# Gate logits put together by GpSimd inside the attention loop of a linear-attention and mixture-of-experts kernel

## Chip, cores and metric

One core of a Trainium2 chip. The metric is the device time of one execution in microseconds (us); less is better. The kernel has one launch, 26,000 instructions, and uses the five engines TensorE (PE), VectorE (DVE), ScalarE (ACT), GpSimd (POOL) and SyncE (SP, which only starts transfers).

## What is computed

The input x is 8 images of 4096 tokens of 512 channels, float32. The reference, cut to what matters:

```python
x = x + attn(layernorm(x), wq, wk, wv, wo)   # D = 64: Q = x wq', K = x wk', V = x wv'
    # energy = K' V ; context = Q energy * sqrt(3/D) ; out = context wo'   (linear attention, no softmax)
x = x + ffn(layernorm(x), gate_w, experts)   # 8 experts of 512 x 512
    # gates = sinkhorn(x gate_w), 8 rounds: clip at 1e-6, divide by the sum over tokens, then over experts
    # each expert takes its 512 largest gates of an image; only values over 0.5 count ("hard")
    # out[token] = routed x @ experts[e] * gate value; where several experts took a token, the last one stays
```

## The kernel before

**Attention loop.** 4096 tokens are 32 tiles of 128 tokens, two tiles are a pair, 16 pairs (`PB`) an image, 128 pairs (`NPAIR`) in all. Step s of the loop projects pair s and attends pair m = s - 18 (`LAG`), whose image's energy is complete by then. For each pair VectorE makes the statistics three steps ahead (`x_stats`, `x_moments`, L782, L787); GpSimd normalises (`normalise`, L397 to L411: variance L402, negated mean L403, power -1/2 L404, two tiles L409, and a standard deviation `sd0` L411) into a ring of four tiles `y0`; TensorE transposes a tile (L1244); ScalarE copies it to float16 (L565) and VectorE makes the rest (L792); TensorE projects (L1258 to L1260), the gate's columns with it; VectorE adds the attention output to x (L803), and ScalarE sums the squares (`square`, L572). ScalarE copies the gate's columns of each step to the buffer `lg` (L590). All engines run through their own queue in order and meet through semaphores. At the first step after an image VectorE and TensorE also make that image's energy product (`g_step`), which makes this step longer.

**Logits.** After the last pair VectorE puts together the gate logits of all 8 images, 256 tiles of 8 experts, 2048 columns: variance (L881, L882), the input's part times `sd0` (L884), plus the attention's part (L889 to L891), times one over the standard deviation (ScalarE's square root L626, then L894 and L895), scaled and clipped twice, in expert order (`G2`, L896) and in token order (`G`, L906), and sums of `G2` over the tiles (L901).

**Sinkhorn rounds.** Eight rounds, each in two halves of four images. TensorE sums `part` over partitions (L1354), VectorE inverts (L914), GpSimd multiplies (L465), VectorE sums rows and inverts (L920, L926), GpSimd multiplies (L474), VectorE sums over tiles (L901). TensorE and ScalarE use the time between for splitting the experts' weights into two float16 parts: ScalarE makes the high part (`expert_high`, L630), TensorE the rest in 4 chunks per expert (L1348, L1349), ScalarE copies it (L635). SyncE loads the experts after the last square; the second four wait for chunks of the first four. In round r TensorE does chunk 0 of expert r between the sums of the two halves and chunks 1 to 3 after the second.

**After it** come a search of 30 steps for each expert's threshold, lists of the routed tokens, and a loop over some 100 tiles of gathered rows, ordered by expert, in which TensorE is the busiest engine.

Of the kernel before, what the change touches and what calls it, by code (L numbers as in the profile page):

```python
# [3 lines left out]
def linear_attention_moe_kernel(nc, x, wq, wk, wv, wo, gate_w, experts, out):  # L4
# [18 lines left out]
    P = 128  # L23
# [3 lines left out]
    CH = E // P  # L27
# [31 lines left out]
    with ctx:  # L59
        def sb(name, shape, dt):  # L60
            return ctx.enter_context(nc.sbuf_tensor(name, shape, dt))
# [4 lines left out]
        def sem(name):  # L66
            return ctx.enter_context(nc.semaphore(name))
# [192 lines left out]
        s_sd = sem("deviations_done")  # L260
        s_part = sem("parts_of_sum_done")
        s_sink = [sem(f"sinkhorn_half{h}_steps") for h in range(2)]
        s_sum = sem("sum_done")
# [58 lines left out]
        def step(r, i, h):  # L322

            return 1 - h + 5 * r + i

        def by_tile(a):
# [51 lines left out]
        def _(pool):  # L378
# [66 lines left out]
            for q, m in enumerate((mask_a, mask_b)):  # L445
# [6 lines left out]
                               pattern=[[-1, P]], channel_multiplier=1).then_inc(s_const2, 1)  # L452

            for q in range(NPAIR):
                normalise(q)


# [3 lines left out]
            def times_inverse_sums(r, h):  # L461

                e, _, c = halves[h]
                pool.wait_ge(s_sink[h], step(r, 1, h))
                nc.gpsimd.tensor_tensor(work_a[:, e].rearrange("p (b t j) -> p b t j", b=HB, j=X),  # L465
                                        gates[:, e].rearrange("p (b t j) -> p b t j", b=HB, j=X),
                                        inv[:, c].rearrange("p (b j) -> p b j", b=HB).unsqueeze(2).to_broadcast([P, HB, TB, X]),
                                        ALU.mult).then_inc(s_sink[h], 1)

            def times_inverse_rows(r, h):  # L470

                e, k, _ = halves[h]
                pool.wait_ge(s_sink[h], step(r, 4, h))
                nc.gpsimd.tensor_tensor(work_a[:, e].rearrange("p (b j t) -> p b j t", b=HB, j=X),  # L474
                                        work_b[:, e].rearrange("p (b j t) -> p b j t", b=HB, j=X),
                                        row_r[:, k].rearrange("p (b t) -> p b t", b=HB).unsqueeze(2).to_broadcast([P, HB, X, TB]),
                                        ALU.mult).then_inc(s_sink[h], 1)
# [8 lines left out]

            pool.wait_ge(s_el, X * CH)
            pool.wait_ge(s_gc, 4)
# [58 lines left out]
        def _(act):  # L547
# [84 lines left out]
            def expert_rest(j):  # L632
                for c in range(CH):
# [5 lines left out]
            for j in range(X):  # L639
                expert_rest(j)  # L640
                if j + 2 < X:
                    expert_high(j + 2)


# [36 lines left out]
            copy_signs(3)  # L681

            act.wait_ge(s_etp, 1)
# [76 lines left out]
        def _(dve):  # L760
# [108 lines left out]

            G2 = Bw  # L870

# [3 lines left out]
            def by_pair(a):  # L875
                return a.rearrange("p (s i) -> p s i", i=2)

            mean_o = lgp[:, LAG:LAG + NPAIR, X:LW:LW // 2 + X]
            dve.wait_ge(s_sq, K)
            dve.wait_ge(s_lg, NPAIR + LAG)  # L880
            chain(V.scalar_tensor_tensor(by_pair(var1), mean_o, (SQ * SLOG) ** -2, mean_o, ALU.mult, ALU.mult))  # L881
            V.scalar_tensor_tensor(var1, ssq1[:, :], 1.0 / E, var1, ALU.mult, ALU.subtract).then_inc(s_var1, 1)  # L882
            dve.wait_ge(s_sd, NPAIR)
            chain(V.tensor_tensor(A.rearrange("p (s i j) -> p s i j", i=2, j=X),  # L884
                                  lgp[:, 0:NPAIR, NA2:NA2 + 2 * X].rearrange("p s (i j) -> p s i j", i=2),
                                  by_pair(sd0[:, :]).unsqueeze(3).to_broadcast([P, NPAIR, 2, X]), ALU.mult))
            for i in range(2):
                a_i = A.rearrange("p (s i j) -> p s i j", i=2, j=X)[:, :, i]
                f = i * (NA2 + 2 * X)  # L889
                ins = V.scalar_tensor_tensor(a_i, lgp[:, LAG:LAG + NPAIR, f:f + X], SGATE / (SQ * SLOG), a_i,  # L890
                                             ALU.mult, ALU.add)  # L891
            chain(ins)
            dve.wait_ge(s_sd1, 1)
            chain(V.reciprocal(r1[:, :], var1))  # L894
            chain(V.tensor_tensor(tiles(A), tiles(A), rows_(r1[:, :]), ALU.mult))  # L895
            chain(V.tensor_scalar(by_expert(G2), A.rearrange("p (b t j) -> p b j t", b=B, j=X), 1.0 / SGATE, CLIP_EPS,  # L896
                                  ALU.mult, ALU.max))
            def expert_sums(a, h):
# [4 lines left out]

            for h in range(2):
                expert_sums(G2, h)
            V.tensor_scalar(G, A, 1.0 / SGATE, CLIP_EPS, ALU.mult, ALU.max).then_inc(s_sink[0], 1)  # L906
            dve.wait_ge(s_sink[0], 1)
# [8 lines left out]
            def row_sums(r, h):  # L916

                e, k, _ = halves[h]
                dve.wait_ge(s_sink[h], step(r, 2, h))
                V.tensor_reduce(row[:, k], A[:, e].rearrange("p (k j) -> p k j", j=X), AX.X, ALU.add).then_inc(s_sink[h], 1)  # L920

# [8 lines left out]
            for r in range(ROUNDS):  # L930
                for h in range(2):
                    row_sums(r, h)
                    reciprocal_of_rows(r, h)
                if r + 1 < ROUNDS:
                    for h in range(2):
                        dve.wait_ge(s_sink[h], step(r, 5, h))
                        expert_sums(A, h)
# [3 lines left out]
            chain(V.tensor_tensor(tiles(G), tiles(A), rows_(row_r[:, :]), ALU.mult))  # L941
            V.engine_nop().then_inc(s_gates, 1)
# [267 lines left out]
        def _(pe):  # L1210
# [128 lines left out]

            def expert_rest(j, chunks):  # L1340

                pe.wait_ge(s_eh, j + 1)
                pe.wait_ge(s_ex[j % 4], 16 * (j // 4 + 1))
                for c in chunks:
# [12 lines left out]

# [53 lines left out]
            pe.wait_ge(s_cmp, 1)  # L1411
            nc.tensor.matmul(bank[7][0:1, 0:TABLE], first_w[0:WX, :], et_c[0:WX, :], start=True, stop=True).then_inc(s_etp, 1)

# [92 lines left out]
```

## Time and profile before

| | us |
|---|---|
| median of 3 runs | 1161.38 (1160.86 to 1163.12) |
| the profiled execution | 1162.19 |
| its span in the profile | 1160.4 |
| busy in the span: TensorE, VectorE, ScalarE, GpSimd | 967.4, 991.0, 728.1, 653.4 |

The profile is one execution. Its span leaves out 1.8 us at the ends. The stretches are: attention loop until about 592 us (from 564 only attending and adding), logits until 608, rounds until 681, search until 763, lists until 850, row loop until the end.

### The profile page before, as it was taken

Reading aid. Unit: us, or ns where it says so; the run is one execution under the profiler, and the core shown is the slowest. Engines: PE = TensorE matmul, PEld = TensorE weight load, DVE = VectorE, ACT = ScalarE, POOL = GpSimd, SP = SyncE. Lnnn points to the kernel's source line nnn. Section 1 sums busy time; section 2 is a strip of 40 time slices with the busy share of each in tenths; the row PEclk is TensorE's granted clock in tenths of the full one; section 3 lists DMA queues with packets and bytes.
Section 4 is the critical chain, followed back from the end, with each engine's and each line's share of the span. In section 5 each row is a group of like instructions: output and inputs, shape, how many; then the busy total and the mean of one; then the engine's idle time right before and its main releaser. Section 6 shows DMA issues by size and latency. Waiting matters only on the chain.

```text
span 1160.4 us, 25952 instructions
## 1 busy us (share of the span) xinstructions
PE 967.4 (83%) x7780; PEld 708.7 (61%) x7781; DVE 991.0 (85%) x2168; ACT 728.1 (63%) x1832; POOL 653.4 (56%) x1103
## 2 busy tenths in 40 slices
PE   7999999999999999999837652212769999999994
PEld 6988888888888888888512221112635555555552
DVE  5999999999999999999787777797967777777773
ACT  3557777777777777777864445513746565565652
POOL 7876666566565666656019961000056666676664
PEclk9999999999999999999977865555979999999998
DMA  5546767777677777776583100000045555455541
GB/s 173 161 135 230 255 224 250 232 245 252 229 246 234 247 242 238 246 231 232 209 320 109 36 1 0 0 0 0 1 125 168 170 165 167 158 173 171 167 150 41
DMA packets 59321, 192.42 MB, mean 166 GB/s; under 512 B 10462, under 2 KB 10462, under 8 KB 59232
## 3 DMA queue, kind: packets, MB, share of 16 engines
q1 hardware_dynamic: 42912, 143.30, 36.9%
q0 software_dynamic: 16320, 47.98, 12.8%
q8 instruction: 51, 0.84, 0.3%
q14 instruction: 38, 0.31, 0.1%
HBM read 103.43 MB, written 93.32 MB: 170 GB/s over the span
## 4 chain that ended last, share of the span: by engine, by line
DVE 46%; PE 26%; issue 12%; POOL 10%; ACT 3%; DMA 1%; POOLq 1%; SPq 0%; DVEq 0%; ACTq 0%
DVE y_pair L792 10%; DVE stats L782 10%; DVE big L803 10%; DVE qkv L796 4%; POOL big L509 3%; POOL work_a L465 2%; POOL work_a L474 2%; PE bank L1451 2%; PE q_banks L1473 2%; PE q_banks L1475 2%; PE q_banks L1474 2%; PE bank L1475 2%; PE bank L1473 2%; PE bank L1474 2%; PE bank L1244 2%
## 5 line engine op out<-in xcount | busy, mean ns | idle before, releaser
L1258 PE MATMUL q_banks<-w_hi,y_pair 128*128 128x200 f16 x1024 | 258.8, 253 | 4.6 <-DVE g_lo L816 4.0
L1259 PE MATMUL q_banks<-w_lo,y_pair 128*128 128x200 f16 x1024 | 258.1, 252 | 0.0
L1260 PE MATMUL q_banks<-w_hi,y_pair 128*128 128x200 f16 x1024 | 258.1, 252 | 0.0
L572 ACT ACTIVATE squares<-big,mvx 128x512 f16<-128x512 f32 x256 | 186.2, 729 | 65.6 <-DVE big L803 65.6
L509 POOL DMA_INDIRECT big<-out_dram,idx_g x104 | 106.6, 1025 | 174.9 <-ACT idx_g L704 141.9
L409 POOL TENSOR_SCALAR y<-big,nm,rs 128x512 f32<-128x512 f32 x256 | 194.6, 767 | 14.0
L565 ACT ACTIVATE y_pair<-bank 128x512 f16<-128x512 f32 x256 | 152.8, 597 | 65.5 <-PE bank L1244 65.5
L792 DVE TENSOR_TENSOR y_pair<-bank,y_pair 128x512 f16<-128x512 f32 x256 | 174.4, 681 | 10.4 <-ACT y_pair L565 10.3
L782 DVE BATCH_NORM_STATS2 stats<-big 128x6 f32<-128x512 f32 x256 | 174.5, 683 | 0.0
L1244 PE MATMUL bank<-ident,y 128*128 128x128 f32 x1024 | 155.0, 275 | 1.6 <-POOL y L409 1.3
L1244 PEld LDWEIGHTS bank<-ident,y 128*128 128x128 f32 x1024 | 126.1, 141 | 46.9 <-POOL y L409 3.2
L500 POOL DMA_INDIRECT out_dram<-big,idx_s x100 | 102.1, 1021 | 71.5 <-issue 70.5
L710 ACT ACTIVATE y_pair<-bank 128x512 f16<-128x512 f32 x98 | 58.5, 597 | 114.7 <-PE bank L1451 114.5
L1258 PEld LDWEIGHTS q_banks<-w_hi,y_pair 128*128 128x128 f16 x1024 | 100.4, 98 | 19.6 <-DVE y_pair L792 12.7
L402 POOL TENSOR_SCALAR vpx<-mvx 128x2 f32<-128x2 f32 x128 | 24.5, 191 | 150.6 <-DVE mvx L787 149.7
L1259 PEld LDWEIGHTS q_banks<-w_lo,y_pair 128*128 128x128 f16 x1024 | 100.7, 98 | 0.6
L1260 PEld LDWEIGHTS q_banks<-w_hi,y_pair 128*128 128x128 f16 x1024 | 100.8, 98 | 0.1
L404 POOL TENSOR_TENSOR rs<-vpx,mhalf 128x2 f32<-128x2 f32 x128 | 90.6, 707 | 10.6
L803 DVE SCALAR_TENSOR_TENSOR big<-bank,big 128x512 f32<-128x512 f32 x128 | 86.5, 676 | 7.4 <-PE bank L1282 7.4
L803 DVE SCALAR_TENSOR_TENSOR big<-q_banks,big 128x512 f32<-128x512 f32 x128 | 85.0, 664 | 3.5 <-PE q_banks L1282 2.7
L721 ACT ACTIVATE y<-big,nmr,rstd 128x512 f32<-128x512 f32 x99 | 79.7, 805 | 0.0
L1159 DVE BATCH_NORM_STATS2 stats<-big 128x6 f32<-128x512 f32 x100 | 68.5, 685 | 6.4 <-DMA big<-out_dram,idx_g 3.3
(273 smaller groups left out, 2425.0 us busy)
## 6 DMA issues: line engine op xcount, KB each, us to landing
big<-in_L_attn_x_dram SPq DMA_DIRECT2D x128, 512.0 KB, 4.4
out_dram<-big SPq DMA_DIRECT2D x128, 512.0 KB, 2.9
big<-in_L_ffn_experts_dram SPq DMA_DIRECT2D x8, 1024.0 KB, 5.3
big<-out_dram,idx_g POOLq DMA_INDIRECT x104, 3.4
out_dram<-big,idx_s POOLq DMA_INDIRECT x100, 2.8
big<-in_L_attn_wo_dram SPq DMA_DIRECT2D x2, 128.0 KB, 2.7
big<-in_L_attn_wq_dram SPq DMA_DIRECT2D x1, 128.0 KB, 2.7
big<-in_L_attn_wk_dram SPq DMA_DIRECT2D x1, 128.0 KB, 2.8
```

What stands on the lines that cost most here:

```text
L409: nc.gpsimd.tensor_scalar(y0[:, k % 4], xr[:, q % RING, i], m[:, i:i + 1], r[:, i:i + 1], ALU.add, ALU.mult).then_inc(s_y, 1)
L500: pool.indirect_dma_start(rows, bass.IndirectOffsetOnAxis(ap=idx_s[:, i:i + 1], axis=0), yo[:, i], None, bounds_check=B * N - 1, oob_is_er ...
L509: pool.indirect_dma_start(xg[:, j], None, rows, bass.IndirectOffsetOnAxis(ap=idx_g[:, j:j + 1], axis=0), bounds_check=B * N - 1, oob_is_er ...
L565: nc.scalar.activation(y_hi[:, k % 4], p_xT[i][:, :], ACT.Copy).then_inc(s_hi, 1)
L572: nc.scalar.activation(squares[:, k % 4], xr[:, m % RING, i], ACT.Square, bias=mvx[:, k, 0:1], scale=-1.0, accum_out=ssq1[:, k:k + 1]).the ...
L782: nc.vector.bn_stats(stats[:, q % 2, i], xr[:, q % RING, i]).then_inc(s_bn, 1)
L792: nc.vector.tensor_tensor(y_lo[:, k % 4], p_xT[i][:, :], y_hi[:, k % 4], ALU.subtract).then_inc(s_lo, 1)
L803: nc.vector.scalar_tensor_tensor(xr[:, m % RING, i], p_out[i][:, :], 1.0 / SQ, xr[:, m % RING, i], ALU.mult, ALU.add).then_inc(s_x1, 1)
L1244: ins = nc.tensor.transpose(p_xT[i][:, c * P:(c + 1) * P], y0[:, k % 4, c * P:(c + 1) * P], ident[:, :])
L1258: nc.tensor.matmul(o, y_hi[:, k % 4, f], w_hi[:, c, w], start=c == 0, stop=False)
L1259: nc.tensor.matmul(o, y_hi[:, k % 4, f], w_lo[:, c, w], start=False, stop=False)
L1260: ins = nc.tensor.matmul(o, y_lo[:, k % 4, f], w_hi[:, c, w], start=False, stop=c == CH - 1)
```

## The change

GpSimd gets a generator `assemble(b)` that puts together the logits of image b in pieces. From the 37th pair on, every `normalise` is followed by one piece; a new image begins every 16 pairs; after the last pair the rest of image 5 and the whole of image 6 follow. One over the deviation comes from the power -1/2 in pieces of 6, 6, 5, 5, 5 and 5 columns. The sum over tiles is a tree of additions. VectorE does only image 7, with ScalarE's square root on 32 columns. The expert-ordered gates now lie in `work_a`, and the rounds' products in `work_b`. TensorE does one chunk in round 0, then one and three per round that belong one round earlier, four after the second sum of the last round, and the last two chunks before the sums that follow the search; ScalarE's copies follow.

```diff
+            def assemble(b):
+                m, k, e = b * PB, slice(b * TB, (b + 1) * TB), slice(b * TB * X, (b + 1) * TB * X)
+                pool.wait_ge(s_sq, (b + 1) * TB)
+                pool.wait_ge(s_lg, m + PB + LAG)
+                link(G.tensor_tensor(by_pair2(sq_o[:, :]), mean_out(m, PB), mean_out(m, PB), ALU.mult))
+                link(G.tensor_scalar(var_p[:, :], ssq1[:, k], (SQ * SLOG) ** 2 / E, None, ALU.mult))
+                link(G.tensor_tensor(var_p[:, :], var_p[:, :], sq_o[:, :], ALU.subtract))
+                link(G.tensor_scalar(var_p[:, :], var_p[:, :], (SQ * SLOG) ** -2, LN_EPS, ALU.mult, ALU.add))
+                yield
+                for f, t in ((0, 6), (6, 12), (12, 17), (17, 22), (22, 27), (27, 32)):
+                    link(G.tensor_tensor(r1[:, b * TB + f:b * TB + t], var_p[:, f:t],
+                                         mhalf[:, 0:1].to_broadcast([P, t - f]), ALU.pow))
+                    yield
+                for i in range(2):
+                    link(G.tensor_scalar(by_pair3(lg_2[:, :])[:, :, i], logits_out(m, PB, i), SGATE / (SQ * SLOG), None, ALU.mult))
+                yield
+                link(G.tensor_tensor(by_pair3(lg_1[:, :]), logits_in(m, PB),
+                                     by_pair2(sd0[:, k]).unsqueeze(3).to_broadcast([P, PB, 2, X]), ALU.mult))
+                yield
+                link(G.tensor_tensor(lg_1[:, :], lg_1[:, :], lg_2[:, :], ALU.add))
+                yield
+                link(G.tensor_tensor(lg_1 by tile, lg_1 by tile, r1[:, k].unsqueeze(2).to_broadcast([P, TB, X]), ALU.mult))
+                yield
+                link(G.tensor_scalar(gates[:, e], lg_1[:, :], 1.0 / SGATE, CLIP_EPS, ALU.mult, ALU.max))
+                yield
+                link(G.tensor_scalar(g2, lg_1 by expert, 1.0 / SGATE, CLIP_EPS, ALU.mult, ALU.max))
+                yield
+                link(add halves of g2: 128 columns)
+                link(64 columns)
+                yield
+                link(32 columns)
+                link(16 columns)
+                link(8 columns, into part)
+                G.engine_nop().then_inc(s_asm, 1)
+            START = 2 * PB + 5
+            work = None
             for q in range(NPAIR):
                 normalise(q)
+                if q >= START and (q - START) % PB == 0:
+                    work = assemble((q - START) // PB)
+                if work:
+                    next(work, None)
+            for _ in work:
+                pass
+            for _ in assemble(B - 2):
+                pass
...
-            pool.wait_ge(s_el, X * CH)
+            pool.wait_ge(s_el, (X - 1) * CH)
...
-            nc.scalar.activation(var1, var1, ACT.Sqrt, bias=eps_1[:, :]).then_inc(s_sd1, 1)
+            nc.scalar.activation(var1[:, 0:TB], var1[:, 0:TB], ACT.Sqrt, bias=eps_1[:, :]).then_inc(s_sd1, 1)
...
-            G2 = Bw
+            G2, S = A, Bw
...
+            dve.wait_ge(s_asm, B - 1)
+            V.tensor_reduce(part[:, (B - 1) * X:BX], G2[:, e_l].rearrange("p (j t) -> p j t", j=X), AX.X,
+                            ALU.add).then_inc(s_part, 2)
+            V.tensor_scalar(G[:, e_l], A_l, 1.0 / SGATE, CLIP_EPS, ALU.mult, ALU.max).then_inc(s_sink[0], 1)
...
-                    expert_rest(r, range(h, 1 + h * (CH - 1)))
+                    n = CH * (r - 1) + 1 + h if r else 0
+                    expert_rest(range(n, n + (h if r == 0 else 1 if h == 0 else CH if r + 1 == ROUNDS else CH - 1)))
...
             nc.tensor.transpose(bank[5][:, 0:BX], spread[0:BX, :], ident[0:BX, 0:BX]).then_inc(s_tot, 1)
+            expert_rest(range(X * CH - 2, X * CH))
             pe.wait_ge(s_part, 2 * ROUNDS + 1)
```

The last lines of `assemble` are told in words here ("by tile", "by expert", and the additions of the tree).

## Rows read from the trace of the kernel before

**Rows 1.** The page: busy us of the engines (share of the span), instructions.

```profile
PE 967.4 (83%) x7780; PEld 708.7 (61%) x7781; DVE 991.0 (85%) x2168; ACT 728.1 (63%) x1832; POOL 653.4 (56%) x1103
```

**Rows 2.** Stages: stretch, its length, each engine's busy us (instructions), PEclk, DMA share, GB/s.

```profile
300.00:450.00 150.00, 147.29 (x1521) 128.12 (x1519) 147.91 (x317) 116.14 (x314) 96.59 (x207) 1.00 0.73 240
...
592.00:608.00 16.00, 2.48 (x5) 1.26 (x6) 15.33 (x12) 5.54 (x4) 1.90 (x1) 0.55 0.78 292
608.00:681.00 73.00, 52.38 (x125) 21.63 (x123) 56.74 (x62) 29.80 (x38) 70.41 (x30) 0.82 0.17 58
```

**Rows 3.** Timeline of DVE, the logits: start us, us, engine, line, operation [idle before <-releaser].

```profile
591.94 0.61 DVE L881 SCALAR_TENSOR_TENSOR y<-lg 128x256 f32<-128x256 f32 x1 [1.65 <-ACT squares L572]
...
593.00 2.29 DVE L884 TENSOR_TENSOR work_a<-lg,sd 128x2048 f32<-128x2048 f32 x1
...
602.11 2.03 DVE L896 TENSOR_SCALAR qT<-work_a 128x2048 f32<-128x2048 f32 x1
604.25 2.35 DVE L901 TENSOR_REDUCE part<-qT 128x32 f32<-128x1024 f32 x2
606.51 1.22 DVE L906 TENSOR_SCALAR gates<-work_a 128x2048 f32<-128x2048 f32 x1
607.76 0.36 DVE L914 RECIPROCAL inv<-bank 128x32 f32<-128x32 f32 x1
```

**Rows 4.** Timeline of ACT before and in the same stretch.

```profile
566.00 0.72 ACT L572 ACTIVATE squares<-big,mvx 128x512 f16<-128x512 f32 x1 [0.49 <-DVE big L803]
...
591.93 1.28 ACT L626 ACT_TABLE_LOAD   x1
593.22 0.51 ACT L626 ACTIVATE y<-y,eps 128x256 f32<-128x256 f32 x1
599.00 1.91 ACT L630 ACTIVATE big<-big 128x2048 f16<-128x2048 f32 x1 [5.27 <-DMA big<-in_L_ffn_experts_dram]
```

**Rows 5.** Timeline of POOL between the loop and the rounds.

```profile
591.98 1.92 POOL L459 IOTA squares<- 128x2048 f16 x1 [37.69 <-ACT squares L572]
608.20 4.66 POOL L465 TENSOR_TENSOR work_a<-gates,inv 128x1024 f32<-128x1024 f32 x2 [14.30 <-DVE inv L914]
```

**Rows 6.** Timelines in the rounds: DVE, PE and POOL.

```profile
617.03 0.36 DVE L914 RECIPROCAL inv<-bank 128x32 f32<-128x32 f32 x1 [0.50 <-PE bank L1354]
617.67 1.22 DVE L901 TENSOR_REDUCE part<-work_a 128x32 f32<-128x1024 f32 x1 [0.28 <-POOL work_a L474]
619.62 0.36 DVE L914 RECIPROCAL inv<-bank 128x32 f32<-128x32 f32 x1 [0.73 <-PE bank L1354]
...
608.53 2.06 PE L1348 MATMUL bank<-big,ident 128*128 128x512 f32 x2
...
639.12 2.35 POOL L465 TENSOR_TENSOR work_a<-gates,inv 128x1024 f32<-128x1024 f32 x1 [0.21 <-DVE inv L914]
```

**Rows 7.** Timeline of POOL, one period of the attention loop.

```profile
542.72 0.19 POOL L402 TENSOR_SCALAR vpx<-mvx 128x2 f32<-128x2 f32 x1 [1.16 <-DVE mvx L787]
543.31 0.71 POOL L404 TENSOR_TENSOR rs<-vpx,mhalf 128x2 f32<-128x2 f32 x1
544.13 1.52 POOL L409 TENSOR_SCALAR y<-big,nm,rs 128x512 f32<-128x512 f32 x2
545.61 0.20 POOL L411 TENSOR_TENSOR sd<-vpx,rs 128x2 f32<-128x2 f32 x1
```

**Rows 8.** Timeline of all engines: the way of that pair's first tile.

```profile
545.59 0.60 PE L1244 MATMUL bank<-ident,y 128*128 128x128 f32 x4
...
546.22 0.60 ACT L565 ACTIVATE y_pair<-bank 128x512 f16<-128x512 f32 x1 [0.25 <-PE bank L1244]
...
547.37 0.68 DVE L792 TENSOR_TENSOR y_pair<-bank,y_pair 128x512 f16<-128x512 f32 x1
```

**Rows 9.** Timeline of PE at the end of the search.

```profile
769.90 0.69 PE L1407 MATMUL bank<-part,before 128*128 128x64 f32 x2 [6.46 <-DVEq L1020]
```

More of the change, by code:

```diff
@@ L141, in linear_attention_moe_kernel @@
         sd0 = sb("sd0", [P, K], F32)
+        lg_1 = sb("lg_1", [P, TB * X], F32)
+        lg_2 = sb("lg_2", [P, TB * X], F32)
+        sq_o = sb("sq_o", [P, TB], F32)
+        var_p = sb("var_p", [P, TB], F32)
         r1 = sb("r1", [P, K], F32)
@@ L261, in linear_attention_moe_kernel @@
         s_part = sem("parts_of_sum_done")
+        s_asm = sem("batches_of_logits_assembled")
         s_sink = [sem(f"sinkhorn_half{h}_steps") for h in range(2)]
@@ L324, in step, with mean_out, logits_in, logits_out @@
             return 1 - h + 5 * r + i
+        def mean_out(m, n):
+            return lgp[:, LAG + m:LAG + m + n, X:LW:LW // 2 + X]
+        def logits_in(m, n):
+            return lgp[:, m:m + n, NA2:NA2 + 2 * X].rearrange("p s (i j) -> p s i j", i=2)
+        def logits_out(m, n, i):
+            f = i * (NA2 + 2 * X)
+            return lgp[:, LAG + m:LAG + m + n, f:f + X]
         def by_tile(a):
@@ L452, in _, with by_pair2, by_pair3 @@
                                pattern=[[-1, P]], channel_multiplier=1).then_inc(s_const2, 1)
+            G = nc.gpsimd
+            def by_pair2(a):
+                return a.rearrange("p (s i) -> p s i", i=2)
+            def by_pair3(a):
+                return a.rearrange("p (s i j) -> p s i j", i=2, j=X)
+            def assemble(b):
[19 more added lines that the diff above has]
+                yield
+                link(G.tensor_tensor(lg_1[:, :].rearrange("p (t j) -> p t j", j=X), lg_1[:, :].rearrange("p (t j) -> p t j", j=X),
+                                     r1[:, k].unsqueeze(2).to_broadcast([P, TB, X]), ALU.mult))
+                yield
+                link(G.tensor_scalar(gates[:, e], lg_1[:, :], 1.0 / SGATE, CLIP_EPS, ALU.mult, ALU.max))
+                yield
+                g2 = work_a[:, e].rearrange("p (j t) -> p j t", j=X)
+                link(G.tensor_scalar(g2, lg_1[:, :].rearrange("p (t j) -> p j t", j=X), 1.0 / SGATE, CLIP_EPS, ALU.mult, ALU.max))
+                yield
+                s = lg_2[:, 0:X * TB // 2].rearrange("p (j t) -> p j t", j=X)
+                link(G.tensor_tensor(s, g2[:, :, 0:TB // 2], g2[:, :, TB // 2:TB], ALU.add))
+                link(G.tensor_tensor(s[:, :, 0:TB // 4], s[:, :, 0:TB // 4], s[:, :, TB // 4:TB // 2], ALU.add))
+                yield
+                link(G.tensor_tensor(s[:, :, 0:TB // 8], s[:, :, 0:TB // 8], s[:, :, TB // 8:TB // 4], ALU.add))
+                link(G.tensor_tensor(s[:, :, 0:TB // 16], s[:, :, 0:TB // 16], s[:, :, TB // 16:TB // 8], ALU.add))
+                link(G.tensor_tensor(part[:, b * X:(b + 1) * X].unsqueeze(2), s[:, :, 0:1], s[:, :, 1:2], ALU.add))
+                G.engine_nop().then_inc(s_asm, 1)
@@ L464, in times_inverse_sums @@
                 pool.wait_ge(s_sink[h], step(r, 1, h))
[L465 removed]
+                nc.gpsimd.tensor_tensor(work_b[:, e].rearrange("p (b t j) -> p b t j", b=HB, j=X),
                                         gates[:, e].rearrange("p (b t j) -> p b t j", b=HB, j=X),
@@ L630, in expert_high, with expert_rest @@
                 nc.scalar.activation(e_hi[:, j], e_f[:, j % 4], ACT.Copy, scale=SX).then_inc(s_eh, 1)
-            def expert_rest(j):
-                for c in range(CH):
+            def expert_rest(j, chunks=range(CH)):
+                for c in chunks:
                     act.wait_ge(s_ep, j * CH + c + 1)
@@ L638, in _ @@
             expert_high(1)
-            for j in range(X):
+            for j in range(X - 1):
                 expert_rest(j)
@@ L642, in _ @@
                     expert_high(j + 2)
+            expert_rest(X - 1, range(2))
             act.wait_ge(s_gates, 1)
@@ L681, in _ @@
             copy_signs(3)
+            expert_rest(X - 1, range(2, CH))
             act.wait_ge(s_etp, 1)
@@ L876, in by_pair @@
                 return a.rearrange("p (s i) -> p s i", i=2)
-            mean_o = lgp[:, LAG:LAG + NPAIR, X:LW:LW // 2 + X]
+            m, k_l, e_l = (B - 1) * PB, slice((B - 1) * TB, K), slice((B - 1) * TB * X, KX)
+            A_l, v_l, r_l = S[:, e_l], var1[:, 0:TB], r1[:, k_l]
             dve.wait_ge(s_sq, K)
             dve.wait_ge(s_lg, NPAIR + LAG)
-            chain(V.scalar_tensor_tensor(by_pair(var1), mean_o, (SQ * SLOG) ** -2, mean_o, ALU.mult, ALU.mult))
-            V.scalar_tensor_tensor(var1, ssq1[:, :], 1.0 / E, var1, ALU.mult, ALU.subtract).then_inc(s_var1, 1)
+            chain(V.scalar_tensor_tensor(by_pair(v_l), mean_out(m, PB), (SQ * SLOG) ** -2, mean_out(m, PB), ALU.mult, ALU.mult))
@@ L883, in _ @@
+            V.scalar_tensor_tensor(v_l, ssq1[:, k_l], 1.0 / E, v_l, ALU.mult, ALU.subtract).then_inc(s_var1, 1)
             dve.wait_ge(s_sd, NPAIR)
-            chain(V.tensor_tensor(A.rearrange("p (s i j) -> p s i j", i=2, j=X),
-                                  lgp[:, 0:NPAIR, NA2:NA2 + 2 * X].rearrange("p s (i j) -> p s i j", i=2),
-                                  by_pair(sd0[:, :]).unsqueeze(3).to_broadcast([P, NPAIR, 2, X]), ALU.mult))
+            chain(V.tensor_tensor(A_l.rearrange("p (s i j) -> p s i j", i=2, j=X), logits_in(m, PB),
+                                  by_pair(sd0[:, k_l]).unsqueeze(3).to_broadcast([P, PB, 2, X]), ALU.mult))
@@ L887, in _ @@
             for i in range(2):
[L888 to L891, printed above, removed]
+                a_i = A_l.rearrange("p (s i j) -> p s i j", i=2, j=X)[:, :, i]
+                ins = V.scalar_tensor_tensor(a_i, logits_out(m, PB, i), SGATE / (SQ * SLOG), a_i, ALU.mult, ALU.add)
@@ L892, in _ @@
             chain(ins)
             dve.wait_ge(s_sd1, 1)
[L894 to L897, printed above, removed]
+            chain(V.reciprocal(r_l, v_l))
+            chain(V.tensor_tensor(A_l.rearrange("p (t j) -> p t j", j=X), A_l.rearrange("p (t j) -> p t j", j=X),
+                                  r_l.unsqueeze(2).to_broadcast([P, TB, X]), ALU.mult))
@@ new lines, in _ @@
+            chain(V.tensor_scalar(G2[:, e_l].rearrange("p (j t) -> p j t", j=X), A_l.rearrange("p (t j) -> p j t", j=X),
+                                  1.0 / SGATE, CLIP_EPS, ALU.mult, ALU.max))
+            dve.wait_ge(s_asm, B - 1)
+            V.tensor_reduce(part[:, (B - 1) * X:BX], G2[:, e_l].rearrange("p (j t) -> p j t", j=X), AX.X,
+                            ALU.add).then_inc(s_part, 2)
+            V.tensor_scalar(G[:, e_l], A_l, 1.0 / SGATE, CLIP_EPS, ALU.mult, ALU.max).then_inc(s_sink[0], 1)
@@ L902, in expert_sums @@
                                 a[:, e].rearrange("p (b j t) -> p b j t", b=HB, j=X), AX.X, ALU.add).then_inc(s_part, 1)
-            for h in range(2):
-                expert_sums(G2, h)
-            V.tensor_scalar(G, A, 1.0 / SGATE, CLIP_EPS, ALU.mult, ALU.max).then_inc(s_sink[0], 1)
             dve.wait_ge(s_sink[0], 1)
@@ L919, in row_sums @@
                 dve.wait_ge(s_sink[h], step(r, 2, h))
-                V.tensor_reduce(row[:, k], A[:, e].rearrange("p (k j) -> p k j", j=X), AX.X, ALU.add).then_inc(s_sink[h], 1)
+                V.tensor_reduce(row[:, k], S[:, e].rearrange("p (k j) -> p k j", j=X), AX.X, ALU.add).then_inc(s_sink[h], 1)
             def reciprocal_of_rows(r, h):
@@ L936, in _ @@
                         dve.wait_ge(s_sink[h], step(r, 5, h))
-                        expert_sums(A, h)
+                        expert_sums(S, h)
                         reciprocal_of_sums(r + 1, h)
@@ L940, in _ @@
                 dve.wait_ge(s_sink[h], step(ROUNDS - 1, 4, h))
-            chain(V.tensor_tensor(tiles(G), tiles(A), rows_(row_r[:, :]), ALU.mult))
+            chain(V.tensor_tensor(tiles(G), tiles(S), rows_(row_r[:, :]), ALU.mult))
             V.engine_nop().then_inc(s_gates, 1)
@@ L1337, in _, with expert_rest @@
                     energy_and_qT(s - 1)
[L1340 to L1344, printed above, removed]
+            def expert_rest(chunks):
+                for n in chunks:
+                    j, c = n // CH, n % CH
+                    pe.wait_ge(s_eh, j + 1)
+                    pe.wait_ge(s_ex[j % 4], 16 * (j // 4 + 1))
                     if j * CH + c >= 2:
@@ L1411, in _ @@
             pe.wait_ge(s_cmp, 1)
+            pe.wait_ge(s_el, X * CH)
             nc.tensor.matmul(bank[7][0:1, 0:TABLE], first_w[0:WX, :], et_c[0:WX, :], start=True, stop=True).then_inc(s_etp, 1)
```

4 lines of the change are left out of this document (2 added, 2 removed).

## The prediction

> **What bounds the kernel now.** I read the page first, then the busy time by stages, then the timeline of single engines where the change acts.
>
> The page and the stages [rows 1, 2] show four stretches. Up to about 564 us runs the attention loop. From 300 to 450 us the vector engine is busy 147.9 of 150 us and TensorE 147.3, while GpSimd is busy 96.6: the loop is bound by VectorE with TensorE close behind, and GpSimd is the one with room. From 592 to 608 us VectorE works alone (15.3 of 16 us; TensorE 2.5, GpSimd 1.9): that is the logits being put together, and everybody waits for it. From 608 to 681 us GpSimd is busy 70.4 of 73 us: the eight Sinkhorn rounds run at its pace. What follows (search, lists, row loop) starts when the rounds end. So a microsecond saved between 592 and 608 moves everything behind it forward; a microsecond that GpSimd adds in the loop costs nothing while it fits in its gaps, and is paid in full where it makes VectorE wait.
>
> **Part 1: VectorE does one image in place of eight.** Its chain of before is [rows 3]: L881 starts at 591.94 and GpSimd's first product starts at 608.20 [rows 5]. In these rows a VectorE instruction costs about 0.16 us plus 1.04 ns per column: 2.29 us for 2048 columns, about 1.2 (half of 2.35, a little more for the overlap) for 1024. The reciprocal on 32 columns is L914's 0.36 us. From the end of an instruction to the start of the next that waits for it pass 0.10 us (604.14, L896's end by its 2.03 us from 602.11, to 604.25). With an eighth of the columns:
>
> L881 on 32 columns: at most 0.61 - 0.23 = 0.38, at least 0.20; I take 0.30, plus 0.11, so L882 starts at 592.35. L882, by the same rule 0.20, but the next doesn't wait and starts 0.12 later: 592.47. The product of 256 columns 0.43 + 0.10: 593.00. Two sums of 128 columns, 0.29 each, overlapping by 0.07, + 0.10: 593.61. Now ScalarE's square root is needed. Its table is loaded from 591.93 to 593.21, whatever the amount of work, and the root took 0.51 us on 256 columns [rows 4], so it ends between 593.5 and 593.7: the chain and the root arrive together, and I let VectorE go on at 593.70. Reciprocal 0.36 + 0.11: 594.17. Product 0.43 + 0.11: 594.71. Scaling into expert order, 2.03 for 2048 columns before, 0.41 + 0.11: 595.23. Sum over tiles 0.43: 595.66. The gates' scaling (1.22 before, 0.29 now) now runs while TensorE sums. From the end of a tile sum to the reciprocal that waits for TensorE pass 0.73 us with TensorE slow: 617.67 + 1.22 to 619.62 [rows 6]. So the reciprocal starts at 596.39, takes 0.36, and GpSimd starts 0.08 later, at 596.83. **Gain 608.20 - 596.83 = 11.4 us**; bounds 10.9 to 11.7 from the root, L881 and the 0.50 us of a fast TensorE [rows 6]. GpSimd's iota (591.98, 1.92 us) is long over by then [rows 5]. The wait for GpSimd's seven images holds nothing back if its work ends by 595.2 (part 2).
>
> **Part 2: GpSimd's pieces in the loop.** This decides the case. A pair of tiles takes GpSimd from 542.72 to 545.81 of a period of 4.25 us, and the idle time before an L402 is 1.16 us [rows 7]. A piece follows each pair, from the 37th pair on, 16 slots per image of which 15 are used; images 0 to 5 run this way (image 5 only in part), image 6 runs after the last pair. Prices: 0.19 us for a two-column operation, a product of two operands 0.20 + 2.1 ns per column (half of 4.66 us for 1024), a scaling 0.19 + 1.1 ns per column (half of 1.52 for 512) [rows 5, 7], and 0.1 us of waiting per dependent step (L404's end at 544.02 to L409 at 544.13). Then: first piece, four operations of 32 columns, 0.98 + 0.4 = 1.4; each 256-column product or sum 0.84; two scalings of 128 columns 0.87; one of 256 columns 0.6; the tree in two pieces 1.0 and 1.05. All but the first lie under 1.16.
>
> The unknown is the power. The only row is L404: 0.71 us for two columns [rows 7]. A plain product of two columns is 0.20 (L411), so 0.51 belongs to the power, and nothing in the trace says how it goes with columns. Lower end: it is one cost per instruction, and six columns take 0.72. Upper end: it is 0.256 us per column, and six columns take 1.73, five 1.48. With s us per column, the lateness that the burst builds up is 0.2 (first piece) + 2 (4s - 0.35) + 4 (3s - 0.35) = 20s - 1.9 us, where 0.35 is 1.16 - 0.71 - 0.1. How late may GpSimd be before VectorE notices? Tile 0 is ready at 544.13 + 0.77 = 544.90 plus 0.05; TensorE transposes it at 545.59, ScalarE copies from 546.22 to 546.82, VectorE wants the copy at 547.37 [rows 8]: 0.64 + 0.50 = 1.14 us in all. So **the stall per image is 20s - 3.04 us, if positive**: nothing up to s = 0.152, 2.08 us at 0.256. Six images give 0 to 12.5 us. After the burst the pieces, all shorter than 1.16, give back 2.6 us and the empty slot 1.16, more than the 3.2 that the upper end builds up, so that images don't add up. I take the middle of the ends, s = 0.128: no stall, plus 0.1 us per image for steps that meet badly, 0.6 in all. The middle, because the only row can't be pulled to either end. If the cover is gone, the price is the formula's.
>
> The Trainium skill (GPSIMD Engine Reference, section 7, Performance pitfalls for Q7 kernels) says that a chain of dependent float operations costs 4 cycles per step and element unless several elements are unrolled. That speaks for the upper end. By that rule the sum would lose 12.5 us; the row of L404 with its single size neither bears it out nor refutes it.
>
> Image 6 after the loop: GpSimd was idle for 37.7 us before its iota at 591.98 [rows 5]. The rest of image 5 (four pieces, 3.5 us) runs from 554.3; image 6 waits for its last square, which ends at 566.7 [rows 4], and takes 8 us plus the powers' 5 to 10: at most 18, ending by 585. That is hidden, with 6 us to spare.
>
> **Part 3: expert splits a round later.** In round 0 TensorE now has one chunk, after both sums. It waits for expert 0, whose high part ScalarE makes from 599.00 to 600.91 [rows 4]; a slow chunk takes 2.06 us and a float16 product of at most 0.6 more, about 2.5 in all [rows 6], so it ends by 603.5. The next sum is wanted when GpSimd has made three products of about 2.35 us and VectorE has summed one, 596.83 + 7.05 + 1.22 = 605.1: 1.6 us of cover. If it were gone, each us late costs one. From then on each round has one chunk and three as before. GpSimd waited once for TensorE's slow sum, 0.21 us [rows 6]; another phase of the clock may make that 0 to 7 times, -0.2 to +1.5 us; I take +0.3. The last round's fourth chunk ends about 1.1 us later than before, still before VectorE's last product is over. Two chunks moved into the search's end: they take 5 us, and TensorE sat idle there for 6.46 us, up to the sum at 769.90 [rows 9]; so they are hidden with 1.4 us to spare. ScalarE and the queues have nothing else there. The exchange of two buffers in the rounds changes no shape: nothing, from both sides.
>
> **The sum.** 1162.19 (this execution) - 11.4 + 0.6 + 0.3 = 1151.7. The median of the runs is 0.8 lower, 1161.38; on it the sum is **1150.9 us**.
>
> **The rivals.**
> A power that goes by its columns (slower side). For it: L404 is 0.51 us dearer than L411 for two columns, and that it should be one cost per instruction isn't visible anywhere. Against it: nothing but the lack of a second size. At s = 0.256 it gives 1150.3 + 12.5 = 1162.8, about no change; it turns slower from s = 0.245 on together with any dearer piece. If the whole 0.71 us goes by columns (0.354 each), six take 2.12 and five 1.77: lateness 0.2 + 2 x 1.06 + 4 x 0.71 = 5.2, stall 4.0 per image, 24 us, 1174.
> A power in between, s from 0.152 to 0.24: loses 0 to 10.6 us, middle 1155.5.
> Sinkhorn rounds wait for TensorE (slow clock, late expert 0): +1.5 to 2, 1152.5. For it the 0.21 us wait [rows 6]; against it the 1.6 us of cover.
>
> **How the numbers follow.** Forecast (s under 0.152) 0.60, its own range 1149.3 to 1152.5; rounds wait 0.05; in between 0.14; linear 0.13, around 1162.8; beyond linear 0.08. A measurement of this kernel can tell 0.2% (2.3 us) from no change. Faster, below 1159.1: 0.60 + 0.05 + 0.12 = 0.77. Same: 0.02 of the in-between and 0.08 of the linear case, 0.10. Slower, above 1163.7: 0.05 of the linear case and 0.08, 0.13. The range runs from 1149.3 (gain 11.7, no waits, 0.4 of scatter) to 1163.0, which takes in the linear power, and leaves out about 0.15.
>
> **What will show it.** The mean time of the power with 128x6 and 128x5 columns: at or below 1.3 and 1.15 us, and no VectorE idle time before L792 or its successor in the loop, if I am right; 1.7 and 1.5 with about 2 us of VectorE idle per image if the rival is. The time from VectorE's first instruction on the logits to GpSimd's first product of the rounds, 4.9 us against 16.3. The rounds themselves, which should keep their length. TensorE's first sum of the search's end must still start right behind its part. The prediction is wrong if VectorE shows gaps in the loop in images 2 to 7, or if the square root's end comes after 593.8 on this clock.

## The result and the profile after

| | before | changed |
|---|---|---|
| median, us | 1161.32 (4 runs) | 1151.83 (1149.96 to 1152.39, 4 runs) |
| ratio | | 0.9911, 95% interval 0.9898 to 0.9923 |
| profiled execution: time, span | 1162.19, 1160.4 | 1149.96, 1148.2 |

The changed kernel is 9.5 us faster by the medians, within the stated range (1149.3 to 1163.0) and 0.9 us above the 1150.9 us forecast. The profiled execution happened to be the fastest of the four; a second set of runs of the same kernel, below, gives 10.9 us.

The logits on VectorE, the counterpart of [rows 3], from the timeline of the changed kernel (start us, us, engine, line, operation [idle before <-releaser]):

```profile
591.46 0.22 DVE L958 SCALAR_TENSOR_TENSOR y<-lg 128x32 f32<-128x32 f32 x1 [1.65 <-ACT squares L646]
591.78 0.19 DVE L959 SCALAR_TENSOR_TENSOR y<-ssq,y 128x32 f32<-128x32 f32 x1
591.89 0.42 DVE L961 TENSOR_TENSOR qT<-lg,sd 128x256 f32<-128x256 f32 x1
592.41 0.50 DVE L965 SCALAR_TENSOR_TENSOR qT<-lg,qT 128x128 f32<-128x128 f32 x2
593.09 0.35 DVE L968 RECIPROCAL r<-y 128x32 f32<-128x32 f32 x1 [0.19 <-ACT y L700]
593.55 0.42 DVE L969 TENSOR_TENSOR qT<-qT,r 128x256 f32<-128x256 f32 x1
594.09 0.39 DVE L971 TENSOR_SCALAR work_a<-qT 128x256 f32<-128x256 f32 x1
594.65 0.42 DVE L974 TENSOR_REDUCE part<-work_a 128x8 f32<-128x256 f32 x1 [0.17 <-DVE work_a L971]
594.99 0.28 DVE L976 TENSOR_SCALAR gates<-qT 128x256 f32<-128x256 f32 x1
595.87 0.71 DVE L990 RECIPROCAL inv<-bank 128x32 f32<-128x32 f32 x2 [0.59 <-PE bank L1431]
```

The chain has the same steps, now of 0.19 to 0.5 us each, and the part of each instruction that doesn't go by columns (0.16 us by [rows 3]) weighs about as much as the part that does. And GpSimd's timeline at the same place, the counterpart of [rows 5]:

```profile
591.50 1.92 POOL L533 IOTA squares<- 128x2048 f16 x1 [8.13 <-ACT squares L646]
596.31 4.65 POOL L539 TENSOR_TENSOR qT<-gates,inv 128x1024 f32<-128x1024 f32 x2 [2.89 <-DVE inv L990]
```

From VectorE's first instruction on the logits to GpSimd's first product of the rounds pass 596.31 - 591.46 = 4.85 us, where they were 16.26: 11.4 us gained. GpSimd's idle time before the iota fell from 37.7 us to 8.1: image 6 sits in it, and ended 8.1 us ahead of time.

What it cost in the attention loop shows in the groups of instructions of GpSimd (line, shapes, count | busy us, mean ns | idle before us):

```profile
L491 POOL TENSOR_TENSOR r<-var_p,mhalf 128x5 f32<-128x5 f32 x28 | 32.7, 1167 | 0.3
...
L491 POOL TENSOR_TENSOR r<-var_p,mhalf 128x6 f32<-128x6 f32 x14 | 18.6, 1326 | 0.2
L508 POOL TENSOR_SCALAR work_a<-lg 128x256 f32<-128x256 f32 x7 | 9.3, 1325 | 0.6
L495 POOL TENSOR_SCALAR lg<-lg 128x128 f32<-128x128 f32 x14 | 7.7, 548 | 1.2
L505 POOL TENSOR_SCALAR gates<-lg 128x256 f32<-128x256 f32 x7 | 7.6, 1081 | 0.6
...
L500 POOL TENSOR_TENSOR lg<-lg 128x256 f32<-128x256 f32 x7 | 5.1, 726 | 0.1
```

and in who waited for whom from 180 to 550 us, first in the changed kernel (engine, line, waited for: us in total, times, longest):

```profile
ACT y_pair L639 <- PE bank L1320: 46.5, 94, 1.5
...
POOL vpx L420 <- DVE mvx L863: 19.8, 15, 2.0
PEld bank L1320 <- POOL y L427: 16.0, 39, 0.6
...
DVE big L879 <- PE bank L1358: 3.7, 5, 0.7
...
DVE y_pair L868 <- ACT y_pair L639: 1.4, 5, 0.3
```

then in the kernel before:

```profile
POOL vpx L402 <- DVE mvx L787: 108.9, 84, 3.1
...
DVE big L803 <- PE bank L1282: 3.7, 5, 0.7
...
DVE y_pair L792 <- ACT y_pair L565: 1.4, 5, 0.3
```

GpSimd waited for VectorE before each of the 84 pairs of this stretch; now it does before 15, so before the other pairs it starts late. TensorE's weight loads feel it 39 times, by 0.6 us at most. VectorE's two entries are the same to 0.1 us: the engine that bounds the loop doesn't feel it.

### The profile page after: what moved, and what is told of

It is laid out like the page before. It is cut to its first block, busy times and chain, and to the rows that moved or that the text cites. A ratio compares the mean times of both kernels' runs of the same rounds, so it can differ in the third digit from the quotient of the medians.

```text
span 1148.2 us, 26217 instructions
## 1 busy us (share of the span) xinstructions
PE 966.7 (84%) x7780; PEld 706.1 (61%) x7781; DVE 978.8 (85%) x2167; ACT 727.1 (63%) x1832; POOL 757.8 (66%) x1257
## 3 DMA queue, kind: packets, MB, share of 16 engines
q0 software_dynamic: 16320, 47.98, 12.8%
## 4 chain that ended last, share of the span: by engine, by line
DVE 45%; PE 25%; issue 12%; POOL 11%; ACT 4%; POOLq 1%; DMA 1%; SPq 0%; DVEq 0%; ACTq 0%
DVE y_pair L868 10%; DVE stats L858 10%; DVE big L879 10%; DVE qkv L872 4%; POOL big L583 3%; POOL qT L548 2%; POOL qT L539 2%; PE bank L1531 2%; PE q_banks L1554 2%; PE q_banks L1553 2%; PE q_banks L1555 2%; PE bank L1555 2%; PE bank L1554 2%; PE bank L1553 2%; DVE mvx L863 2%
## 5 line engine op out<-in xcount | busy, mean ns | idle before, releaser
L427 POOL TENSOR_SCALAR y<-big,nm,rs 128x512 f32<-128x512 f32 x256 | 194.7, 768 | 14.0
L868 DVE TENSOR_TENSOR y_pair<-bank,y_pair 128x512 f16<-128x512 f32 x256 | 174.4, 681 | 9.8 <-ACT y_pair L639 9.7
L1320 PEld LDWEIGHTS bank<-ident,y 128*128 128x128 f32 x1024 | 122.7, 141 | 55.7 <-POOL y L427 19.9
L1554 PE MATMUL q_banks<-big,y_pair 128*128 x192 | 73.6, 383 | 0.0
```

The lines of the kernel that those rows point to most:

```text
L427: nc.gpsimd.tensor_scalar(y0[:, k % 4], xr[:, q % RING, i], m[:, i:i + 1], r[:, i:i + 1], ALU.add, ALU.mult).then_inc(s_y, 1)
L868: nc.vector.tensor_tensor(y_lo[:, k % 4], p_xT[i][:, :], y_hi[:, k % 4], ALU.subtract).then_inc(s_lo, 1)
L1320: ins = nc.tensor.transpose(p_xT[i][:, c * P:(c + 1) * P], y0[:, k % 4, c * P:(c + 1) * P], ident[:, :])
L1554: nc.tensor.matmul(p_out[i % 2][:, :], y_hi[:, i, f], e_lo[:, j, c], start=False, stop=False)
```

## The experiments

The runs came in two sets, each with its own runs of the kernel before beside them: median 1161.96 us in the first (`again`, `old_splits`, `splits_only`, `early_half`) and 1162.59 in the second. So gains are read from each set's own before. The changed kernel ran in the first set only; a run of the second set is compared with it by their two gains.

**The changed kernel once more**, without an edit.

> The changed kernel once more, unaltered. If the profiled execution (12.2 us under that of before) shows the change's true worth, the median gain over before is 11 to 12 us. If that execution was a lucky one, as the other three of 1151.8 to 1152.4 us suggest, the gain is 9 to 10 us, and a profile of a longer execution should show the missing 1 to 2 us in the row loop, whose length the change doesn't touch, or in the Sinkhorn rounds (expected there: 73.1 us from GpSimd's first product to VectorE's last).

Measured: 1151.05 us against 1161.96; ratio 0.9907 (0.9891 to 0.9924), 10.9 us. The profile has a span of 1149.1 us, VectorE's first instruction on the logits at 591.92, GpSimd's first product at 596.76 (4.84 later) and the last product of VectorE in the rounds at 670.0, 73.2 us on. Against before, with 591.94, 608.20 and 681.6, the three distances differ by 0.0, 11.4 and 0.2 us, and the span by 11.3. From that product to the end of the span pass 479.1 us; they were 478.8 before and in the first profile of the changed kernel. The profiles account for 11.3 and 12.2 us, as the first alternative had it; the median of 10.9 lies between the two alternatives and decides neither. What is left between 9.5 and 10.9 lies within the two intervals; no stage shows a loss beyond 0.3 us.

**Part 3 undone**: the splits in their old order.

```diff
...
-                    n = CH * (r - 1) + 1 + h if r else 0
-                    expert_rest(range(n, n + (h if r == 0 else 1 if h == 0 else CH if r + 1 == ROUNDS else CH - 1)))
+                    expert_rest(range(CH * r + h, CH * r + 1 + h * (CH - 1)))
...
-            expert_rest(range(X * CH - 2, X * CH))
```

ScalarE's copies go back to their old order with them.

> The changed kernel with part 3 undone: chunk 0 of expert r again between the two sums of round r. My theory: the second sum of round 0 then waits behind chunk 0, which waits for expert 0 (high part ready at about 600.4 us), so GpSimd's second product starts at about 604 instead of 598.7 us, 5 to 6 us later, and later chunks that wait for experts 1 and 2 may add 1 to 3 us: 5 to 9 us slower than the changed kernel. Rival: the splits' order is harmless, since GpSimd sets the pace; then it is within 1 us of the changed kernel.

Measured: 1156.38 us, ratio to before 0.9953 (0.9936 to 0.9969): 5.3 us slower than the changed kernel in the same set. The timelines of TensorE and GpSimd:

```profile
596.06 0.64 PE L1430 MATMUL bank<-part,ones 128*128 128x32 f32 x2 [6.14 <-DVE part L973]
601.53 2.08 PE L1424 MATMUL bank<-big,ident 128*128 128x512 f32 x2 [4.84 <-ACT big L704]
603.40 0.63 PE L1425 MATMUL bank<-big,nid 128*128 128x512 f16 x1
603.83 0.47 PE L1430 MATMUL bank<-part,ones 128*128 128x32 f32 x2
```

```profile
597.24 2.34 POOL L539 TENSOR_TENSOR qT<-gates,inv 128x1024 f32<-128x1024 f32 x1 [2.89 <-DVE inv L989]
604.78 2.35 POOL L539 TENSOR_TENSOR qT<-gates,inv 128x1024 f32<-128x1024 f32 x1 [5.20 <-DVE inv L989]
```

The second sum (603.83) stands in TensorE's queue behind a chunk that waits 4.84 us for expert 0. GpSimd waits 5.20 us for it. My theory holds at its lower end; behind it GpSimd waits only once more in the rounds, about 0.2 us, so experts 1 and 2 cost nothing more. Without part 3 the change would have brought about half: 5.6 us.

**Part 3 alone**, on the kernel before: the lines of the change for TensorE's and ScalarE's splits and GpSimd's wait, nothing else.

> The kernel before with part 3 alone. My theory: the splits hide in both orders, so it is within 1 us of before (about -0.5, since four chunks right before the transpositions leave TensorE at its fast clock there: 3.2 in place of 3.7 us). Rival: the order costs in the rounds or at the search's end by itself, 1 to 2 us slower than before, which would explain why the median gain was 9.5 and not 11.4 us.

Measured: 1162.01 us against 1161.96, ratio 0.9999 (0.9989 to 1.0009). By itself the order costs and brings nothing that these runs can tell, which is about 1.2 us either way; it earns its 5.3 us only where the logits end early. The faster clock that I had hoped for is in the trace (the first transposition behind the rounds takes 0.65 us, L1366, where L1362 took 1.12 before), but not in the median. The rival's 2 us are out, its 1 us just about.

**The pieces alone**: the kernel before with `assemble` and its calls, and VectorE still doing all images behind them.

```diff
             dve.wait_ge(s_lg, NPAIR + LAG)
+            dve.wait_ge(s_asm, B - 1)
```

> The kernel before with GpSimd's pieces added and nothing taken off VectorE: it still puts together all eight images, after waiting for GpSimd. What GpSimd computes is overwritten. Priced by itself is what the pieces cost the attention loop. My theory (nothing, since the lateness of a burst, 1.2 us, stays at what the chain to VectorE forgives, 1.14 us): within 1 us of before. Rival: the bursts cost 0.2 to 0.3 us an image, 1 to 2 us in all.

Measured: 1163.14 us against 1162.59, ratio 1.0004 (0.9995 to 1.0014). VectorE's waits from 180 to 550 us are again 3.7 and 1.4 us. So the pieces cost between nothing and 1.6 us, best 0.5: within my 1 us, and an upper end that reaches into the rival's. The traces don't show where 0.5 us would sit. VectorE's first instruction on the logits starts at 592.94 us here, at 591.46, 591.92 and 592.39 in the profiles of the changed kernel (twice) and of the run with the old splits, and at 591.94 and 591.98 in the two profiles without pieces: the scatter is larger than the effect.

**A power in three pieces, and in one.** These two test the formula on which the prediction's range rested.

```diff
-                for f, t in ((0, 6), (6, 12), (12, 17), (17, 22), (22, 27), (27, 32)):
+                for f, t in ((0, 11), (11, 22), (22, 32)):
```

> The changed kernel with the power in three pieces of 11, 11 and 10 columns in place of six of 6 and 5. From the measured 1.17 us for 5 and 1.33 for 6 columns, 0.155 us per column on 0.40, they take 2.1, 2.1 and 1.95 us. My theory, the prediction's formula: lateness 0.15 + 0.99 + 0.99 + 0.84 = 3.0 us, less 1.14 us that the chain forgives: 1.8 us of VectorE idle time per image, 11 us slower than the changed kernel. Rival 1: GpSimd works three steps ahead of TensorE, so the loop forgives a whole period more (4.2 us): no change. Rival 2: every excess over the gap is paid at once: 3.0 us per image, 18 us slower.

Measured: 1164.53 us against 1162.59, ratio 1.0015 (1.0006 to 1.0025). Beside the 10.9 us gain of the changed kernel that is 12.8 us lost, 2.1 per image, where 11 were expected. The powers took 2.11 and 1.95 us, as worked out. VectorE's timeline shows the stalls of one image:

```profile
248.86 0.69 DVE L868 TENSOR_TENSOR y_pair<-bank,y_pair 128x512 f16<-128x512 f32 x1 [0.90 <-ACT y_pair L639]
...
253.94 0.69 DVE L868 TENSOR_TENSOR y_pair<-bank,y_pair 128x512 f16<-128x512 f32 x1 [0.75 <-ACT y_pair L639]
```

0.90 + 0.75 = 1.65 us, and over the five bursts between 180 and 550 us this wait grew from 1.4 to 10.4 us, 1.8 per image: the formula's 1.8. Both rivals (0 and 18 us) are out. The 0.3 us per image between this and the 2.1 by the medians isn't traced; the intervals of the two runs are wide enough for it.

The same with `((0, 32),)`:

> The changed kernel with the power in one piece of 32 columns (5.4 us by the same two numbers). My theory: lateness 0.15 + 4.3 = 4.4 us, less 1.14: 3.3 us per image, 20 us slower than the changed kernel. Rival 1 (a whole period more forgiven): no change. Rival 2 (all paid): 4.4 per image, 27 us slower.

Measured: 1180.19 us against 1162.59, ratio 1.0148 (1.0131 to 1.0165); 28.5 us lost beside the changed kernel, 4.75 per image where I expected 3.3. The number is that of rival 2, but the timelines say otherwise. TensorE, ScalarE and VectorE behind the long power:

```profile
247.86 1.12 PE L1320 MATMUL bank<-ident,y 128*128 128x128 f32 x4 [3.60 <-POOL y L427]
```

```profile
249.01 0.60 ACT L639 ACTIVATE y_pair<-bank 128x512 f16<-128x512 f32 x1 [4.62 <-PE bank L1320]
```

```profile
249.64 0.69 DVE L868 TENSOR_TENSOR y_pair<-bank,y_pair 128x512 f16<-128x512 f32 x1 [3.78 <-ACT y_pair L639]
250.25 0.68 DVE L858 BATCH_NORM_STATS2 stats<-big 128x6 f32<-128x512 f32 x1
251.65 0.69 DVE L879 SCALAR_TENSOR_TENSOR big<-bank,big 128x512 f32<-128x512 f32 x1 [0.72 <-PE bank L1358]
```

and the stretches of 4 us (length, busy us of PE, PEld, DVE, ACT, POOL, granted clock, DMA share, GB/s):

```profile
240.00:244.00 4.00, 4.00 (x45) 3.54 (x43) 4.00 (x10) 3.10 (x10) 4.00 (x2) 1.00 0.81 262
244.00:248.00 4.00, 0.40 (x3) 0.15 (x2) 1.86 (x5) 0.39 (x2) 3.63 (x6) 0.97 0.80 262
248.00:252.00 4.00, 4.00 (x27) 3.40 (x28) 1.64 (x3) 1.88 (x5) 3.47 (x8) 0.60 0.02 4
252.00:256.00 4.00, 4.00 (x45) 3.60 (x43) 3.90 (x9) 3.31 (x9) 3.09 (x8) 1.00 0.70 231
```

TensorE sat idle for 3.60 us, and in the next stretch its granted clock is 0.60: mostly the lower level of 1.2 GHz. The transposition took 1.12 us in place of 0.60, which makes VectorE's first stall 3.78 in place of 3.3, and the slow products behind it cost VectorE another 0.72 us: 4.5 us in all for this image. It is no single case: from 180 to 550 us these two waits add up to 18.0 us more than in the changed kernel, over four such stalls, again 4.5 each. The lateness was paid less the chain's slack, plus the clock. In the run with three pieces TensorE's wait was 0.88 us and its clock 1.00 throughout, and there the formula fits. Rival 2 (27 us) hits the total of 28.5 by accident.

**The first half's product ahead of image 7.** The sums of images 0 to 3 are complete long before image 7, but `part`'s two increments come together at the end.

```diff
-                    pe.wait_ge(s_part, 2 * r + h + 1)
+                    pe.wait_ge(s_asm, HB) if r + h == 0 else pe.wait_ge(s_part, 2 * r + h + 1)
...
+            reciprocal_of_sums(0, 0)
             dve.wait_ge(s_sq, K)
...
-                pool.wait_ge(s_sink[h], step(r, 1, h))
+                pool.wait_ge(s_sink[h], 1 if r + h == 0 else step(r, 1, h))
```

with the iota behind the first product and the chunks one place later, three at the search's end (not shown).

> A version beyond the change: the sums, the reciprocal and GpSimd's first product of images 0 to 3 no longer wait for image 7; they run right after TensorE's last product of the attention loop (from 589.3 us), the iota behind them, and every chunk of the expert splits one place later, three at the search's end. My theory: GpSimd is the pace of the rounds and has one product of 2.35 us less behind the logits: 2.3 us faster than the changed kernel, GpSimd's first product at about 590.5 and its second still at 596.3 us. Rival: VectorE's row sums can't follow (2.2 us after image 7 for the first half), or chunk 0 now delays the first sum of round 1: gain under 1 us.

Measured: 1149.50 us against 1161.96, ratio 0.9891 (0.9874 to 0.9907): 1.55 us faster than the changed kernel in its set, less than the 2.3 expected. VectorE's timeline, then GpSimd's:

```profile
592.05 1.10 DVE L965 SCALAR_TENSOR_TENSOR y<-lg 128x32 f32<-128x32 f32 x1 [1.39 <-ACT squares L646]
```

```profile
590.75 2.34 POOL L536 TENSOR_TENSOR qT<-gates,inv 128x1024 f32<-128x1024 f32 x1 [7.30 <-DVE inv L960]
```

The product was where I wanted it. But VectorE's first instruction on the logits, 0.22 us in the changed kernel, took 1.10 and ended at 593.15, just behind the product's end at 593.09. It reads two operands from SBUF, the on-chip memory that GpSimd's product reads too. Of the 0.88 us that this cost, 0.19 came back at the square root, for which VectorE no longer waited. That is a new cause, so the next run moves the product away from it, and with it the sum and the reciprocal that it needs.

```diff
+        first_product = qT_w[:, RING * P:RING * P + KX // 2]
...
+                if s == NPAIR:
+                    sum_of_half(0, 0)
...
+                if s == NPAIR + 1:
+                    reciprocal_of_sums(0, 0)
```

> As early_half, with the first half's sum and reciprocal placed in the step after TensorE's last projection, and GpSimd's first product written to a free buffer right behind image 6, at 583 to 586 us, so that it no longer runs beside VectorE's first instruction on image 7. My theory: in early_half that instruction, which reads two operands from SBUF, took 1.10 in place of 0.22 us because GpSimd's product was reading SBUF until 593.1 us; with the product moved it takes 0.22 us again, and the kernel is 0.9 to 1.0 us faster than early_half, 2.3 us faster than the changed kernel. Rival: the 1.10 us has another cause (the order of the waits); then the instruction stays at 1.1 us and the time at early_half's.

Measured: 1148.69 us against 1162.59, ratio 0.9880 (0.9863 to 0.9896), 13.9 us. The timelines of VectorE and GpSimd:

```profile
592.32 0.21 DVE L968 SCALAR_TENSOR_TENSOR y<-lg 128x32 f32<-128x32 f32 x1 [1.66 <-ACT squares L648]
```

```profile
584.33 2.36 POOL L538 TENSOR_TENSOR qT<-gates,inv 128x1024 f32<-128x1024 f32 x1
592.36 1.92 POOL L557 IOTA squares<- 128x2048 f16 x1 [5.67 <-ACT squares L648]
```

The instruction takes 0.21 us again. It now runs beside GpSimd's iota, which reads nothing, as it did in the changed kernel (591.46 and 591.50), where it took 0.22. So it isn't a busy GpSimd as such that held it. The product's output buffer and the place of the reciprocal changed in the same edit and were not tested apart; what speaks for the product is that the 1.10 us ended 0.06 us behind it. From its start to VectorE's last product of the rounds pass 668.1 - 592.32 = 75.8 us; they were 668.4 - 592.05 = 76.4 in the run before and 670.0 - 591.92 = 78.1 in the changed kernel: 2.3 us, as expected, the length of the hidden product. Against the run before it the expected 0.9 to 1.0 us came out as 0.6 by this distance and 1.4 by the two gains. This version is the fastest measured here.

## Why the prediction was right, point by point

The range of 1149.3 to 1163.0 us took in the main rival's 1162.8, so landing in it says little. The forecast case's own range, 1149.3 to 1152.5, also holds the 1151.83, and the points below say how much of that was the mechanism and how much luck.

**VectorE's chain.** 4.85 us against 4.9 worked out. The terms: L958 0.22, where I took 0.30; the root ended early and held VectorE for 0.19 us; the tile sum waited 0.17 us that I didn't have; TensorE's two sums together put 0.80 us (595.07 to 595.87) between the tile sum and the reciprocal, where I took 0.73 from a single one. They cancel.

**The power.** Middle of the ends, s = 0.128, threshold 0.152. Measured: 0.715 us for two columns, 1.167 for five, 1.326 for six, 2.114 for eleven and 5.424 for thirty-two. That is 0.40 us plus 0.157 per column: neither end. The formula gives 20 x 0.157 - 3.04 = 0.1 us per image, 0.6 in all, against the 0.5 (0 to 1.6) of the run with the pieces alone. Taken strictly, the forecast case (s under 0.152) didn't come true: the measured s lies 0.005 us beyond its limit, at the very foot of the case in between (0.152 to 0.24, to which I had given 0.14). The price there is all but the forecast's. The signs that I named, at most 1.3 and 1.15 us for six and five columns, were missed by 0.03 and 0.02; the other sign, no new idle time of VectorE, came true. That s fell so near the limit and not at 0.2 is luck: the middle of two ends was a choice for want of a row. The power was the deciding number: with half as many pieces the gain is gone.

I had taken the rule of the Trainium skill (GPSIMD Engine Reference, section 7, Performance pitfalls for Q7 kernels), 4 cycles per element on a dependent float chain, as speaking for the upper end, my 0.256 us per column. The trace agrees with it only in that there is a cost per column, 0.157 us; 0.2 us of the 0.51 are a cost per instruction.

**The other pieces.** Here a step failed, without harm. I said that all but the first lie under 1.16 us. The scalings with two operations take 1.08 and 1.33 us on 256 columns, 1.16 and 1.40 with the wait to the next, where I had 0.6, from L409's 1.1 ns per column; the two of 128 columns take 1.25 with their waits where I had 0.87. The products and the sums were a little cheaper than priced. In image 6 the eight pieces behind the powers ran from 575.57 to 583.36 us: 7.8 us, where mine add up to 6.6. So by the prediction's sum GpSimd recovers some 1.5 us and not 2.6, is late before most pairs, and lives on the slack of 1.14 us in the chain of tile, transposition and copy. That slack was right: VectorE idles 1.8 us per image in the run with three pieces, as 3.0 - 1.14 says.

**Image 6.** It ran from 566.40 to 583.36, 17.0 us; I had at most 18, ending by 585.

**Expert splits.** Chunk 0 ended at 602.99, and the next sum started at 604.62: 1.6 us of cover, as worked out. Price without the order: 5.3 us. GpSimd waits twice for 0.21 us in the rounds (608.29 and 636.71), where it waited once; yet the rounds are 0.2 to 0.3 us shorter, not the 0.3 us longer that I had added. The two chunks at the search's end took 3.3 us, not 5, because the clock rose: the same pair of products took 2.00 and then 1.02 us. TensorE sat idle for 3.24 us behind them.

**The sum.** 11.4 gained, 0.5 lost in the loop, 0.2 more gained in the rounds: 11.1, against 9.5 and 10.9 by the medians. The forecast was 10.5, of which 11.4 were gained in the chain. The sum came out by its terms, except that the 0.3 us for the rounds has the wrong sign and the 0.5 us for the loop can't be told from zero.

## What to carry to other kernels

Work moved to an engine off the bound cost next to nothing here up to two numbers that a profile shows beforehand: the engine's idle time per period (1.16 us), and the slack of the chain from its result to the engine that bounds (1.14 us). A burst was charged with its total excess less that slack, once; when the stall grew to 3.3 us, what TensorE's clock then cost came on top. Cut such work so that the pieces fit the gap, and measure the one instruction whose price per column the trace doesn't show before deciding on the cut. When the end of a serial part moves forward, look in every in-order queue for what now stands ahead of the critical instruction: here a chunk waiting for a load would have taken back half.

## What was new about the hardware

- GpSimd's power cost 0.40 us per instruction and 0.157 us per column (measured at 2, 5, 6, 10, 11 and 32 columns), its scaling with two operations (multiply, maximum) 1.08 us for 256 columns and 1.33 with a transposed read (L505 and L508), while a scaling by two column operands took 0.77 for 512 (L427).
- A VectorE instruction with two SBUF operands ended only with GpSimd's product: 1.10 us against 0.22 and 0.21 beside an iota, which reads nothing. The Trainium skill states it (SBUF — State Buffer, Who interferes with whom): such an instruction contends with a GpSimd instruction that reads SBUF, not with one that only writes it, and one with at most one SBUF input, outside the 2-port modes, doesn't contend. The traces agree as far as they reach: the slow case had two such operands beside a read, the 0.22 and 0.21 us had them beside a write alone; and in the loop, where VectorE reads at most one operand from SBUF, L868 took 681 ns on average with GpSimd busy for 128.2 of 150 us (300 to 450 us), as L792 did when it was busy for 96.6.
- TensorE's clock: an idle wait of 0.88 us left it at 2.4 GHz, one of 3.60 us was followed by 4 us at a mean of 0.60, and it was back at 1.00 in the next stretch. In this loop that made a stall worked out at 3.3 us into one of 4.5.
